# Order of the value matmuls and the next head's products within a step of attention

## What was changed

In a step of the loop the value matmuls of head `n` are issued directly behind the scores; the next head's products and the turns of finished outputs come after them. Only TensorE's program is touched; the orders of ScalarE, VectorE, GpSimd and the queues stay, as do all waits and buffers.

```diff
@@ tensor_heads, inside for n, for s
                     tensor_scores(e, n + 1, 0)
                 if n == -1 and s == 8:
                     tensor_kpnorm(e, 1)
+                if n >= 0:
+                    tensor_av(e, n, s)
                 if n + 1 < HEADS:
                     tensor_fill(e, n + 1, s)
                 if s == 14 and n > 0:
                     tensor_turn_out(e, n - 1, 3, n + 1, s)
                 if s in TURN_AT and n >= 0:
                     tensor_turn_out(e, n, TURN_AT[s], n + 1, s)
-                if n >= 0:
-                    tensor_av(e, n, s)
         tensor_turn_out(e, HEADS - 1, 3, HEADS, 19)
```

## The program it belongs to

```python
q = rmsnorm(h @ Wqa) @ Wqb             # per head: 128 plain + 64 rotary columns
ckv = h @ Wkva                         # 512 compressed + 64 rotary columns
kv = rmsnorm(ckv[..., :512]) @ Wkvb    # per head: 128 key + 128 value columns
query = concat(q_nope, rope(q_pe)); key = concat(k_nope, rope(k_pe))
attn = softmax(causal(query @ key.T * scale))
x = x + (attn @ v) @ Wo
x = x + layernorm(x) @ sum_r(factors[r]) / sqrt(8) + bias
```

## Where the time went without the edit

| what | value |
|---|---|
| time, median of 3 | 3183.02 us |
| the profiled execution's own time | 3185.43 us |
| its span, slowest core | 3183.9 us |
| spans of the 8 cores | 3171.3 to 3183.9 us |
| TensorE (PE) busy | 3053.8 us, 96% |
| VectorE (DVE) busy | 1401.3 us, 44% |
| ScalarE (ACT) busy | 1193.8 us, 37% |
| GpSimd (POOL) busy | 361.6 us, 11% |
| PE busy from 640 to 1000 us, within the heads | 352.49 of 360 us |
| granted TensorE clock there | 1.00 |

### Its profile

How to read it: one execution, slowest core, us unless ns; L and a number is a source line. 1 busy time by engine, 2 the same in 40 slices (tenths; PEclk the granted TensorE clock), 3 DMA queues, 4 the chain that set the end, 5 groups by cost and what they waited for, 6 DMA issues and landing times.

```text
span 3183.9 us, 62549 instructions; the slowest of 8 cores (3171.3 to 3183.9 us)
## 1 busy us (share of the span) xinstructions
PE 3053.8 (96%) x22360; PEld 1847.0 (58%) x22360; DVE 1401.3 (44%) x2894; ACT 1193.8 (37%) x1793; POOL 361.6 (11%) x354
## 2 busy tenths in 40 slices
PE   5999999799999999989999999999899999999998
PEld 4999999455555555545555555555444444444444
DVE  3454544454545545534555455454233333333332
ACT  2333333155565555645565655656111100110010
POOL 0111100011111101100111101100111111111111
PEclk8999999999999999999999999999999999999999
DMA  9333543266666667696667666632822322223221
GB/s 206 108 130 114 122 97 64 37 115 122 128 135 127 128 122 129 132 232 136 120 124 138 124 128 123 132 71 65 268 93 93 106 93 80 93 93 106 93 80 53
DMA packets 106932, 370.88 MB, mean 116 GB/s; under 512 B 8528, under 2 KB 53584, under 8 KB 75792
## 3 DMA queue, kind: packets, MB, share of 16 engines
q0 software_dynamic: 39776, 212.36, 34.8%
q1 hardware_dynamic: 66864, 154.52, 14.5%
HBM read 340.63 MB, written 78.91 MB: 132 GB/s over the span
## 4 chain that ended last, share of the span: by engine, by line
PE 87%; DVE 4%; issue 3%; SPq 3%; DMA 3%; ACT 1%; DVEq 0%; ACTq 0%
PE psA L366 14%; PE psB L743 14%; PE psA L716 13%; PE psB L552 9%; PE psB L649 7%; PE psA L631 6%; PE psA L629 6%; PE psB L516 5%; PE psB L580 4%; PE psB L495 3%; SPq L1302 2%; DMA sinR<-sinnc 1%; PE psB L731 1%; PE psB L538 1%; PE psB L389 1%
## 5 line engine op out<-in xcount | busy, mean ns | idle before, releaser
L1223 ACT ACTIVATE ptpool<-psA 128x1024 bf16<-128x1024 f32 (+2 forms) x640 | 573.3, 896 | 554.2 <-PE psA L631 549.3
L743 PE MATMUL psB<-f_g,ln2T 128*128 128x512 bf16 x2048 | 452.9, 382 | 9.2 <-DMA f_g<-f_s 7.5
L716 PE MATMUL psA<-act,otp 128*128 128x512 bf16 x2048 | 453.7, 380 | 1.4 <-ACT otT L1212 1.1
L629 PE MATMUL psA<-QnT,KnT 128*128 128x512 bf16 (+3 forms) x1280 | 438.3, 347 | 0.0
L631 PE MATMUL psA<-QpeT,kpeT 65*128 65x512 bf16 (+3 forms) x1280 | 432.9, 348 | 0.0
L552 PE MATMUL psB<-act,wqbnh 128*128 128x512 bf16 x1536 | 395.0, 380 | 23.4 <-DVE QnT L919 14.1
L366 PE MATMUL psA<-ln1T,wa_bf 128*128 128x256 bf16 x3584 | 409.5, 273 | 0.0
L366 PEld LDWEIGHTS psA<-ln1T,wa_bf 128*128 128x128 bf16 x3584 | 348.5, 98 | 39.4
L649 PEld LDWEIGHTS psB<-Vh,ptpool 128*128 128x128 bf16 x4352 | 288.3, 97 | 135.5 <-issue 47.5
L649 PE MATMUL psB<-Vh,ptpool 128*128 128x129 bf16 x4352 | 352.5, 220 | 10.1 <-DVE ptpool L986 3.1
L743 PEld LDWEIGHTS psB<-f_g,ln2T 128*128 128x128 bf16 x2048 | 201.3, 98 | 255.4 <-issue 17.6
(11 more groups left out here) (111 smaller groups left out, 3092.4 us busy)
## 6 DMA issues: line engine op xcount, KB each, us to landing
acc_f<-fac POOLq DMA_DIRECT2D x128, 1024.0 KB, 8.6
xs<-x SPq DMA_DIRECT2D x32, 1024.0 KB, 5.9
xr<-x SPq DMA_DIRECT2D x32, 1024.0 KB, 5.5
out<-xr SPq DMA_DIRECT2D x32, 1024.0 KB, 4.1
ot_s<-otT SPq DMA_DIRECT2D x32, 512.0 KB, 4.4
otp<-ot_s SPq DMA_DIRECT2D x15, 1024.0 KB, 8.3
wqbnh<-wqbn POOLq DMA_DIRECT2D x32, 384.0 KB, 5.9
wo_s<-wo POOLq DMA_DIRECT2D x16, 512.0 KB, 6.1
```

Source lines behind the costliest of these rows:

```text
L629: e.matmul(out=psA[:, so + col:so + col + wd], lhsT=KnT[hb][:, kt * 128:(kt + 1) * 128], rhs=QnT[hb][:, q0:q0 + wd], start=(col != 256), s ...
L716: ins = e.matmul(out=psA[:, g * 512:(g + 1) * 512], lhsT=ot[:, hh, (i % 2) * 128:(i % 2) * 128 + 128], rhs=wo_v[:, g, hh, :], start=(hh == ...
L743: ins = e.matmul(out=psB[:, g * 512:(g + 1) * 512], lhsT=ln2T[i % 2][:, kb * 128:(kb + 1) * 128], rhs=f_g[g][:, kb * 512:(kb + 1) * 512], ...
L1223: e.activation(out=ptpool[:, po:po + w], in_=psA[:, so:so + w], func=AF.Exp).then_inc(s_pt, 1)
```

## Forecast, written ahead of the run

TensorE was taken to bound the heads; 8.7 us of new pauses a head, less about 0.6 us of shrinking waits, gives 8.1 us times 31 heads, 250 us: 3183 + 250 = 3433 us. Predicted 3430 us, range 3340 to 3500.

## On the chip

The kernel now needs 7.6% more time.

The kernel took 3426.37 us, median of 3 runs (before 3183.02): ratio 1.0763, 95% interval 1.0717 to 1.081, so 7.6% slower. The profiled execution's slowest core has a span of 3424.8 us against 3183.9, 240.9 us more, and the same 62,549 instructions.

What follows compares the result with a forecast made beforehand.

Steps and rivals of the forecast that it cites:

- The sum of the prediction: Value matmuls of nine steps in one head pause for VectorE's masks or `o_st`, 8.7 us in all.
- step 10: Value matmuls wait some 1.2 us for masks ending at 921.35, with only 0.35 us of narrow scores as cover.
- a head's start: Value matmuls of step 0 wait some 1.6 us, behind `Vh`, the division into `o_st` and the first two masks.
- the prediction's way to a small loss: VectorE catches up during pauses, old product waits vanish; 1 us lost a head, about 3215 us; within 2%: 0.05.
- the old waits of the products for `QnT` and `Vh`: TensorE's product matmuls wait for these VectorE results about 0.6 us a head; the change shrinks that.
- ScalarE would still be in time: From a step's scores to its value matmuls about 2.3 us still lie, against 1.0 us of exponential.

## Review

### Why the prediction was right

**The main cause.** The change lost 7.6% because VectorE works in order and its masks and output divisions stand behind its work on the previous step's products, while TensorE now wants their results one block of products earlier. The value matmuls waited 5.3 us for masks and outputs before and 256.2 us after. When only VectorE's order was changed to fit (the division, then the next step's masks, ahead of its work on the products), with TensorE's order left as the change made it, these waits fell to 6.0 us and the kernel took 1.0016 times (1.0005 to 1.0027) the time before: 3189 us instead of 3426.

**Each part has its price.** With the masks alone moved ahead of VectorE's work on the products the changed kernel took 3310 us, with the division alone moved ahead 3317 us; the value matmuls' waits for VectorE were then 126.4 and 152.1 us. In each step the time followed these waits: 130 us less of waiting gave 116 us, 104 us less gave 110 us.

**The sum of the prediction, place by place.** The prediction read from the trace before when VectorE would be done, and set against it the scores that TensorE still has in between. In one period of the trace after, the pauses were:

| value matmuls of step | forecast us | measured us |
|---|---|---|
| 0 | 1.6 | 1.74 |
| 4 | 0.9 | 0.88 |
| 5 | 0.5 | 0.46 |
| 6 | 1.2 | 1.19 |
| 10 | 1.2 | 1.20 |
| 11 | 0.7 | 0.62 |
| 12 | 1.5 | 1.40 |
| 18 | 0.7 | 0.66 |
| 19 | 0.4 | 0.22 |
| sum | 8.7 | 8.37 |

Over 31 heads 8.37 us make 259 us; the whole trace has 250.9 us more of these waits. It works because VectorE's times hang on the end of the products: at step 10 and at a head's start its rows lie as far behind the products as before, to 0.01 us, and each pause starts anew from there. No pause shrank the next, which was the prediction's way to a small loss.

The working shown is looser than its results. For step 10 it takes the masks' end at 921.35, the products' end near 919.9 and 0.35 us of scores, which leaves 1.1 us and not 1.2; and 768 columns at the products' rate are 0.39 us. For a head's start 945.8 less 944.0 less the same scores is 1.45 us and not 1.6. The trace after shows what the sum does not name: at step 10 the masks end 1.05 us after the last score matmul, and the value matmuls start 0.15 us after that.

**What comes back.** The prediction let the old waits of the products for `QnT` and `Vh` shrink by 0.6 us a head, 19 us. The wait for `QnT` fell from 14.1 to 1.5 us, and that of the first keys for `Vh`, 9.6 us before, is no longer among the waits of any size: some 22 us.

**The exponentials.** The prediction said that ScalarE would still be in time. The waits of the value matmuls for it are 1.3 us in the trace after (0.8 before). It was nearer than the prediction thought, though. It set 2.3 us of TensorE work against 1.0 us of exponential and left out what ScalarE has to do before; 0.38 us were left at one step, as the last section shows.

**The accounts.** TensorE's idle time (span less busy) rose from 130.1 to 347.9 us, by 217.8, and its busy time by 23.1 for the same matmuls; together 240.9, the difference of the spans. The busy part is probably the tail of the last score matmul, which other matmuls cover when no pause follows: four products are shown as 1.03 us, while the matmul behind them starts 0.87 us after their start. But 0.16 us at each of 276 pauses would be 44 us, so the sum does not close and the cause of the 23.1 us stays open; no run isolates it. The Trainium skill (Perfetto Trace Analysis, Tensor Engine Instruction (MATMUL, LD_WEIGHTS)) says that the end of a matmul in a profile is estimated from its size and not observed; 1.03 us shown against 0.87 us to the next start agree with that.

**Luck in the last per cent.** The prediction's pauses, 8.7 us in 31 heads, are 270 us, and 250.9 us came. The 23.1 us of busy time were in no term of the sum, and neither were some 11 us by which other waits of TensorE shrank. These partly cancel, so it is in part luck that 3430 us came within 4 us of the 3426 measured. The pauses by themselves were forecast to within 8%.

**In order.** That VectorE does not pass a waiting instruction is seen where the kernel before got the masks moved ahead: VectorE stood for 1.82 us at a mask whose exponentials were not there, the move of `Vh` behind it came 1.61 us after the start of its products instead of 1.17, and the kernel took 3237 us, 1.6% more than before. The Trainium skill (PSUM — Partial Sum Buffer, Engine vs sequencer instructions) calls the queues of ScalarE, VectorE and GpSimd strict first-in-first-out; the 1.82 and 1.61 us agree.

### What to carry to other kernels

When one engine's order is changed, go through every wait of the moved instructions and ask where the releasing engine has that work in its own order; a busy share of 44% says nothing about it. Two in-order engines have to be turned together: here the new order on TensorE alone cost 7.6%, the masks moved ahead on VectorE alone cost 1.6%, and TensorE's new order with masks and division moved ahead gave back the old time, 0.2% above it, and no more. The pauses here could be forecast place by place from the trace before, as the end of the releasing work against the work still left in between, because VectorE's distance from the products did not move.

### What the runs showed of the hardware

TensorE paused some 276 times for up to 1.8 us in the heads, without a fall of its granted clock in the stretch read. That stretch, 700 to 2200 us after (busy us and instructions of PE, PEld, DVE, ACT and POOL, then the granted clock, DMA share and GB/s):

```profile
700.00:2200.00 1500.00, 1274.80 (x9978) 737.28 (x9979) 649.28 (x1575) 732.23 (x962) 136.65 (x191) 1.00 0.59 116
```

The clock is 1.00, the 2.4 GHz level, with TensorE busy for 85% of the stretch; before it was 1.00 as well, at 97%. So no part of the loss is a slower clock.

The exponentials had less to spare than forecast. The timeline after at step 14 of a head:

```profile
915.79 0.72 ACT L1205 ACTIVATE QpeT<-lnrow,cvals 1x512 bf16<-1x512 f32 x1
...
916.53 1.02 ACT L1223 ACTIVATE ptpool<-psA 128x1024 bf16<-128x1024 f32 x1
...
917.93 0.62 PE L649 MATMUL psB<-Vh,ptpool 128*128 128x129 bf16 x8
```

They end at 917.55, 0.38 us before the matmuls that use them. ScalarE first had the logarithm and the exponential of the norms to do: the latter (the first row) ends at 916.51, and the exponentials start right behind it. A kernel in this order with a little more on ScalarE in these steps would wait there too; that was not tried.
